# Loading q of a later head chunk by chunk, and k ahead of the last chunk, in a two-layer attention kernel

### Which function is being tuned?

```python
q = jnp.einsum('btc,hdc->bhtd', x, Wq)
k = jnp.einsum('btc,hdc->bhtd', x, Wk)
...
scores = jnp.einsum('bhid,bhjd->bhij', q * scale, k)
probs = jax.nn.softmax(scores, axis=-1)
attn = jnp.einsum('bhij,bhjd->bihd', probs, v)
```

### What was edited?

For heads 2 to 15 the q part of a load is cut into four chunks of 512 columns. Chunks 0, 1 and 2 of head n+2 are each issued in head n, once the scores of that chunk of head n are done, ahead of the `load_row` and `turn_output` of the same pass. At the end of head n, when all its scores are done, k of head n+2 is issued, and then q's chunk 3. The loads of heads 0 and 1 stay whole, with q ahead of k. The counts that TensorE waits for are changed to match.

```diff
--- before.py
+++ after.py
@@ -638,15 +638,21 @@
                             for part in range(2):
                                 sp.dma_start(qk_dram[w, part, j * P:(j + 1) * P, :], stage[g % 4][part]).then_inc(qk_stored[g % 4], 16)
 
-                    def load_qk(n):
-                        s = n % 2
-                        rows = slice(n * D, (n + 1) * D)
+                    def load_k(n):
+                        s, rows = n % 2, slice(n * D, (n + 1) * D)
                         sp.dma_start(k_a[0:D, s, :], qk_dram[1, 0, rows, :]).then_inc(a_loaded[s], 16)
                         sp.dma_start(k_a[D:P, s, :], qk_dram[1, 0, rows, :]).then_inc(a_loaded[s], 16)
-                        sp.dma_start(q_a[0:D, s, :], qk_dram[0, 0, rows, :]).then_inc(a_loaded[s], 16)
-                        sp.dma_start(q_a[D:P, s, :], qk_dram[0, 1, rows, :]).then_inc(a_loaded[s], 16)
-                        sp.dma_start(q_b[0:D, s, :], qk_dram[0, 0, rows, :]).then_inc(b_loaded[s], 16)
                         sp.dma_start(k_b[0:D, s, :], qk_dram[1, 1, rows, :]).then_inc(b_loaded[s], 16)
+
+                    def load_q(n, c0, c1):
+                        s, rows, cols = n % 2, slice(n * D, (n + 1) * D), slice(c0 * QC, c1 * QC)
+                        sp.dma_start(q_a[0:D, s, cols], qk_dram[0, 0, rows, cols]).then_inc(a_loaded[s], 16)
+                        sp.dma_start(q_a[D:P, s, cols], qk_dram[0, 1, rows, cols]).then_inc(a_loaded[s], 16)
+                        sp.dma_start(q_b[0:D, s, cols], qk_dram[0, 0, rows, cols]).then_inc(b_loaded[s], 16)
+
+                    def load_qk(n):
+                        load_q(n, 0, NCH)
+                        load_k(n)
 
                     def load_row(n, c):
                         sp.wait_ge(sem["mx_ready"], past["mx_ready"] + n * NCH + c + 1)
@@ -682,9 +688,6 @@
                     for c in range(NCH - 1):
                         load_row(0, c)
                     for n in range(H):
-                        if 1 <= n < H - 1:
-                            sp.wait_ge(sem["scores_ready"], past["scores_ready"] + n * ST)
-                            load_qk(n + 1)
                         load_row(n, NCH - 1)
                         if 1 <= n < H - 1:
                             sp.wait_ge(sem["pv_done"], past["pv_done"] + PV_CREDIT + n * ST)
@@ -699,9 +702,16 @@
                             sp.wait_ge(sem["mask_zero"], past["mask_zero"] + 2)
                             load_mask(3, bd_mask3, sem["mask3_loaded"])
                         for c in range(NCH - 1):
+                            if n + 2 < H:
+                                sp.wait_ge(sem["scores_ready"], past["scores_ready"] + n * ST + last_of[c] + 1)
+                                load_q(n + 2, c, c + 1)
                             if n + 1 < H:
                                 load_row(n + 1, c)
                             turn_output(n, c)
+                        if n + 2 < H:
+                            sp.wait_ge(sem["scores_ready"], past["scores_ready"] + (n + 1) * ST)
+                            load_k(n + 2)
+                            load_q(n + 2, NCH - 1, NCH)
                     turn_output(H - 1, NCH - 1)
 
                 @block.gpsimd
@@ -736,7 +746,7 @@
                     def piece(n, slot, p):
                         i, kc = p // NCH, p % NCH
                         if p == 0:
-                            pe.wait_ge(sem[f"a_loaded{slot}"], past[f"a_loaded{slot}"] + 32 * n + (32 if slot else 64))
+                            pe.wait_ge(sem[f"a_loaded{slot}"], past[f"a_loaded{slot}"] + 80 * n + (-16 if slot else 64))
                         if not (first(n) and p < 2):
                             pe.wait_ge(sem["work_copied"], past["work_copied"] + n * NP + p - 1)
                         pe.matmul(work[p % 2], q_a[:, slot, i * P:(i + 1) * P], k_a[:, slot, kc * QC:(kc + 1) * QC],
@@ -747,7 +757,7 @@
                         c, kt = steps[i]
                         kt += kk
                         if kk == 0 and i == 0:
-                            pe.wait_ge(sem[f"b_loaded{slot}"], past[f"b_loaded{slot}"] + 16 * n + (16 if slot else 32))
+                            pe.wait_ge(sem[f"b_loaded{slot}"], past[f"b_loaded{slot}"] + 40 * n + (-8 if slot else 32))
                         if kk == 0 and (i == 0 or steps[i - 1][0] != c):
                             pe.wait_ge(sem[f"row{c}"], past[f"row{c}"] + n * 16 * QB + 16 * QB)
                         if kk == 0 and not (first(n) and i < 2):
@@ -1045,7 +1055,7 @@
             for s in range(2):
                 for name, total in (("pv_stored", 32 * UNITS // 2), ("mix_stored", 64), ("pv_loaded", 16 * UNITS // 2),
                                     ("bd_loaded", 16 * GT * UNITS // 2), ("v_stored", 16 * UNITS // 2), ("v_loaded", 16 * H // 2),
-                                    ("a_loaded", 64 * H // 2), ("b_loaded", 32 * H // 2), ("o_stored", 16 * 2 * H)):
+                                    ("a_loaded", 64 + 160 * (H // 2 - 1)), ("b_loaded", 32 + 80 * (H // 2 - 1)), ("o_stored", 16 * 2 * H)):
                     past[f"{name}{s}"] += total
             for s in range(4):
                 past[f"qk_stored{s}"] += 32 * 4
```

### What does the profiler show before the change?

The page is one execution under the profiler, slowest core; times in us unless marked ns, Lnnn a source line. Parts: engine busy times, 40 slices in busy tenths (PEclk is TensorE's granted clock), DMA queues, the critical chain, the costliest instruction groups (busy, mean ns, idle before and its releaser), DMA issues. The chain is left out here.

```text
span 4561.5 us, 94329 instructions
## 1 busy us (share of the span) xinstructions
PE 3900.7 (86%) x34059; PEld 2521.8 (55%) x34059; DVE 3525.5 (77%) x4934; ACT 3190.7 (70%) x5230; POOL 69.3 (2%) x47
## 2 busy tenths in 40 slices
PE   3589998999989979999999984699899899999787
PEld 1236565565556646555555662266556555656655
DVE  6668888888888748777777837588888888888655
ACT  2378787888878648777777842588788787887322
POOL 0000000000000000000000000000000000000011
PEclk7879999999999979999999997799999999999888
DMA  4842423223233100000000017722422423222200
GB/s 117 222 122 34 55 34 47 37 33 53 33 48 38 19 19 1 2 2 2 2 2 2 2 43 197 190 30 35 51 34 32 52 33 48 36 33 34 58 1 10
DMA packets 558768, 210.23 MB, mean 46 GB/s; under 512 B 491888, under 2 KB 527856, under 8 KB 558208
## 3 DMA queue, kind: packets, MB, share of 16 engines
q1 hardware_dynamic: 558208, 203.02, 25.9%
HBM read 114.72 MB, written 88.08 MB: 44 GB/s over the span
## 5 line engine op out<-in xcount | busy, mean ns | idle before, releaser
L964 DVE TENSOR_TENSOR prob<-prob 128x1024 f16<-128x1024 f32 x1024 | 1346.7, 1365 | 332.8 <-ACT prob L861 225.1
L855 ACT ACTIVATE fold<-psum 128x512 f16<-128x512 f32 x2048 | 1202.6, 608 | 254.1 <-PE psum L742 226.3
L775 PE MATMUL psum<-vpack,prob 128*128 128x129 f16 x8192 | 1166.1, 224 | 74.3 <-DVE prob L964 57.3
L777 PE MATMUL psum<-vpack,prob 128*128 128x129 f16 x8192 | 1161.9, 223 | 0.0
L861 ACT ACTIVATE prob<-psum 128x1024 f32<-128x1024 f32 x1024 | 1048.8, 1029 | 22.4 <-PE psum L758 22.1
L775 PEld LDWEIGHTS psum<-vpack,prob 128*128 128x128 bf16 x8192 | 811.9, 100 | 266.9 <-DVE prob L964 126.5
L777 PEld LDWEIGHTS psum<-vpack,prob 128*128 128x128 f16 x8192 | 816.9, 100 | 212.3 <-issue 14.6
L742 PE MATMUL psum<-qkv 128*128 128x512 f16 x2048 | 814.2, 401 | 128.1 <-DMA qkv<-qk_dram 92.5
L757 PE MATMUL psum<-qkv 128*128 128x512 f16 x2048 | 793.0, 387 | 38.5 <-issue 35.9
L758 PE MATMUL psum<-qkv 65*128 65x512 f16 x2048 | 795.6, 388 | 0.0
L950 DVE TENSOR_TENSOR fold<-fold 128x2048 f16<-128x2048 f16 (+2 forms) x768 | 599.7, 781 | 68.1 <-ACT fold L855 50.6
(11 more groups left out here) (216 smaller groups left out, 4330.1 us busy)
## 6 DMA issues: line engine op xcount, KB each, us to landing
qkv<-qk_dram SPq DMA_DIRECT2D x192, 256.0 KB, 6.6
pv_dram<-arena SPq DMA_DIRECT2D x32, 512.0 KB, 4.2
qk_dram<-fold SPq DMA_DIRECT2D x32, 512.0 KB, 5.4
v_dram<-arena SPq DMA_DIRECT2D x16, 1024.0 KB, 6.7
vpack<-v_dram SPq DMA_DIRECT2D x32, 512.0 KB, 10.5
o_dram<-o_now SPq DMA_DIRECT2D x128, 128.0 KB, 2.1
arena<-o_dram SPq DMA_DIRECT2D x128, 128.0 KB
qk_dram<-qkv SPq DMA_DIRECT2D x16, 512.0 KB, 4.3
```

Of the source, the lines that this page charges most:

```text
L775: pe.matmul(o_ps[:, b, 0:2 * D + 1], p_hi(i)[:, cols], v, start=kt == 0 and b % 2 == 0, stop=False, skip_group_check=True)
L777: mm = pe.matmul(o_ps[:, b, 0:2 * D + 1], p_lo(i)[:, cols], v, start=False, stop=kt == NT - 1, skip_group_check=True)
L855: act.activation(fold[:, gr % 2, i % 2, kc * QC:(kc + 1) * QC], work[p % 2], ACT.Copy, scale=1.0 / MAX_UNIT).then_inc(sem["work_copied"], 1)
L964: dve.tensor_tensor(p_lo(i), prob[:, i % PB, :], p_hi(i), ALU.subtract).then_inc(sem["lo_done"], 1)
```

### How fast was the old version?

| | before |
|---|---|
| median of 3 runs | 4567.12 us (4554.02 to 4575.41) |
| profiled execution | 4563.17 us, span 4561.5 us |
| busy over the span | PE 86%, VectorE 77%, ScalarE 70% |
| busy from 950.3 to 1030.4 us (80.1 us, from one load of q and k to the next) | PE 73.67, VectorE 69.63, ScalarE 66.73 us |
| `qkv<-qk_dram` transfers | 192 of 256 KB, median 6.6 us from issue to landing |
| mean granted TensorE clock | 0.929 |

### What was predicted before the run?

TensorE was taken to bound the two non-causal layers, VectorE and ScalarE close behind. Shorter wait plus 1.5 us of clock made 4.5 us a head, 126 us over 28 heads, about 112 after VectorE's share: 4455 us (4405 to 4520).

### Did it help?

Run time went up by 0.83%.

| | before | after |
|---|---|---|
| median of 3 runs | 4567.12 us | 4602.49 us (4600.83 to 4603.48) |
| ratio to before | | 1.0083, 95% interval 1.0058 to 1.0107 |
| profiled execution, span | 4563.17 us, 4561.5 us | 4602.49 us, 4600.7 us |
| mean granted TensorE clock | 0.929 | 0.925 |

A forecast was written before the change was run, and what follows sets the result against it.

The forecast's parts named there:

- That TensorE's wait for q and k is what bounds a head boundary: Third step of head n: TensorE reaches head n+1's first maximum piece and must wait for q and k, 92.5 us in all.
- That this wait stands in all 28 heads, some of it booked elsewhere: Two non-causal layers: profile shows the wait in 19 places, code in 14 heads of each layer, the rest booked elsewhere.
- That the wait would shrink by 3 us a head, since 960 KB stand behind the issue in place of 1.5 MB: End-of-head load: at the measured rates 960 KB has moved at about 957.7, so the wait falls from 5.4 to about 2.4 us.
- its strongest way to end slower: 1 KB rows make the last q chunk and row loads land later; wait grows 1.5 us a head, about 4610 us; slower 0.03.
- That the issue of k stays where it is, since the queue is free only then: End of head: the queue is free only after the last head's output, so k's issue stays and only bytes behind it change.
- The clock: In and just behind the wait it fell to 0.66 and 0.50; a shorter wait gains about 1.5 us more a head.
- That the mid-head q transfers cost nothing: The nine q transfers added for each head run in mid-head, where the DMA engines are nearly idle.

### Why was the prediction wrong?

The forecast was 4455 us (4405 to 4520), from the reading that less data behind a fixed issue means an earlier landing. The kernel took 4602.49 us. In what follows, `k_a` and `q_a` are the buffers that a head's first maximum piece multiplies (TensorE's first product of q and k of the next head, from which each query's maximum is found), and `k_b` is k's low part, which only the scores read. The maxima go in four small transfers into a row of `q_b`, and v follows them.

**Main cause.** The change puts `k_b`, which the first maximum piece doesn't need, ahead of the last q chunk, which it does. That chunk is then still under way when SyncE issues the four small transfers of maxima, and in the head shown its upper half lands 11.2 us after its issue, instead of 7.3 with only the maxima held back (medians of 28 heads 10.2 and 6.3). With the maxima held back until it had landed, and v issued ahead of them, the kernel took 4507.55 us (ratio to before 0.9904); with `k_b` moved behind q instead, 4510.44 us (0.9888); and the change's order alone, on whole q, took 4631.35 us (1.0160). Over the kernel TensorE's wait for q and k rose from 92.5 to 170.6 us.

**That TensorE's wait for q and k is what bounds a head boundary: right in 19 of 28 heads.** Kernels with a wait of 69.8 to 78.5 us took 4502 to 4510 us, one with 137.5 took 4575, those with 166 and 171 took 4631 and 4602, and with the wait gone altogether (the load issued ahead of the output) the kernel took 4408.60 us.

**That this wait stands in all 28 heads, some of it booked elsewhere: mis-sized.** In the other nine heads of the kernel before, `q_a` had landed 0.2 to 4.1 us before the first piece began. TensorE had lost its time just ahead, in a stall of 2.6 to 4.3 us that is put down to issue, and in most of them in a wait for ScalarE. In one such head `q_a` landed at 548.8 us, and the first piece began without idle time at 552.36:

```profile
543.38 0.60 PE L757 MATMUL psum<-qkv 128*128 128x512 f16 x1 [4.27 <-issue]
...
546.91 0.29 PE L775 MATMUL psum<-vpack,prob 128*128 128x129 f16 x1 [1.65 <-ACT o_sb L868]
...
552.36 0.38 PE L742 MATMUL psum<-qkv 128*128 128x512 f16 x1
```

So even a wait shorter by 3 us would have given that in 19 heads and not in 28.

**That the wait would shrink by 3 us a head, since 960 KB stand behind the issue in place of 1.5 MB: this is the step that failed.** It counted all bytes of the load, as if the first piece waited for all six transfers. The piece waits for `k_a` and `q_a` alone. Before, these were the first four, 1 MB, and the last of them landed at 960.5 us (issued 952.14, 8.4 us); the other 512 KB came behind. After, they are first, second, fourth and fifth, with 896 KB up to the last: at best an eighth less, not three eighths. Of that nothing was seen: the first piece started 13.8 us after the first issue instead of 10.35 in the heads shown. Bytes at a mean rate set little of it in any case: with `k_b` last only 640 KB are left up to the last of `q_a`, and its median landing, 9.2 us after the first issue of k, is just 0.6 us sooner than with 1 MB before. The sum also took bytes moved for bytes landed: the packets of `q_a` had ended at 958.8 us, and the landing is on record at 960.5. And of the 819 KB moved from 951 to 957 us some 128 KB were the output's read, in packets of 256 bytes.

**What is issued behind the load was left out of the sum.** The maxima and v were in the forecast only as victims: its strongest way to end slower had the last q chunk, in rows of 1 KB, and the transfers behind it land late. The maxima are the main cause, and v adds to it. Before, the last packet of `q_a` ended at 958.8 us and the first 2-byte packet of the maxima began at 960.2. One place further back the two met: the chunk's packets ran from 976.9 to 980.8 us, those of the maxima began at 977.8, and the chunk's packets of 1 KB took 142 ns in the mean and up to 714, against 84 and 164 with maxima and v held. That 1 KB rows would be the trouble in themselves is refuted by the same packets (84 ns, where one of 4 KB takes some 290, is about a sixth more for a byte, and little on 64 KB) and by the 4510.44 us with `k_b` last. That the slower case had the right direction and, with 4610 us, nearly the right time was luck; slower was given a chance of 0.03.

**That the issue of k stays where it is, since the queue is free only then: true of the change, and the larger matter.** k's buffer is free some microseconds earlier: issued as soon as the head's scores are done, k goes out 6.9 us earlier against the store of output chunk 2. SyncE, which runs its program in order, stood in the wait for the output of chunk 2. With the load ahead of that output, on top of `k_b` last, the kernel took 4408.60 us, 102 us less than the 4510.44 with `k_b` last alone; the cut of q had given 50 us (4560.11 to 4510.44).

**The clock.** It was expected to gain 1.5 us a head from a shorter wait. The wait grew, and the stretch at 1.2 GHz with it: 0.53, 0.50, 0.50 and 0.77 in the four windows of 3 us from 980 to 992, where before it was 0.66, 0.50 and 0.70 in the three from 957 to 966. By these figures it is an estimated 10.2 us at the lower level against 6.8.

**That the mid-head q transfers cost nothing: not contradicted.** TensorE's wait for VectorE's low parts even fell by 25.0 us, and with the order put right the cut made the kernel faster.

The Trainium skill, "DMA: Bandwidth & Descriptors", section "Queues, rings and completion order", says that each DMA engine takes descriptors in ring order, that a transfer is spread over up to 16 of them, and that transfers need not complete in the order in which they were issued. In the kernel before the six transfers landed one behind the other, 956.6 us for the first and 966.5 for the last. In the kernel after, the lower half of q's chunk landed at 979.4 us, ahead of `k_b` at 980.2, which was issued before it; that agrees with the last. From ring order alone one would expect that the maxima, issued 1.6 us behind q's last transfer, don't hold up q's chunk; here the measurement decides. Why they do is not settled: the records don't say which of the 16 engines served a packet, and no run changed the shape of the maxima.

### What carries over to other kernels?

Count up to the last transfer that the waiting instruction needs, not up to the end of the load, and put what it doesn't need last; then look at what is issued in the next few microseconds behind it. A cut into chunks takes less off a wait than its bytes suggest: here 640 KB in place of 1 MB brought the landing forward by 0.6 us. Before shrinking a transfer on an in-order queue, ask how long its buffer has been free when it is issued: here an issue some microseconds earlier was worth twice the cut.

### What was not expected of the hardware?

Four transfers of 0.2 KB, 512 packets of 2 bytes, issued after a transfer of 64 KB delayed its landing from 6.9 to 11.2 us, together with the v behind them, and to 9.3 us without it. 512 KB of v in packets of 256 bytes, issued sooner, without the maxima, left it at 7.3 us. The page of the Trainium skill "DMA: Bandwidth & Descriptors" gives 512 bytes as the least size for full rate ("Specifications"); the packets of 2 bytes, 8 to 9 ns each in the run that held maxima and v back, show that their own time is not what is lost, and the harm is done to others. A read of 128 KB in packets of 256 bytes into eight partitions, issued 0.34 us ahead of k, goes with a first landing of k after 6.3 us, where it took 3.9 with k issued ahead of it.
